# A split attention and expert kernel: order of the prologue, the attention loop and the routing, and the engine of one 16-bit copy

**Trace summary.** One profiled execution on the slowest core, in us unless ns is written; L12 is line 12 of the kernel. 1 busy time (PEld: TensorE's weight loads), 2 busy tenths in 40 slices (PEclk: granted clock), 3 DMA queues, 4 the chain that ended last, 5 costly groups with the idle time before them and its releaser, 6 DMA issues.

```text
span 1052.4 us, 22884 instructions
## 1 busy us (share of the span) xinstructions
PE 962.6 (91%) x8266; PEld 629.9 (60%) x8266; DVE 589.0 (56%) x1093; ACT 530.4 (50%) x946; POOL 484.9 (46%) x414
## 2 busy tenths in 40 slices
PE   5768999999999976779998999999999999999994
PEld 3325555555555544557776767767676766666662
DVE  5925989898987674585564553333333333333331
ACT  4547888888887854744444443322232323232321
POOL 3337777777776653238764501323222222323232
PEclk9877999999999987889999999999999999999998
DMA  9723997899997443549998856666666676676753
GB/s 322 280 54 97 254 273 233 200 290 269 295 245 239 125 131 114 167 128 350 374 356 314 304 150 127 98 108 102 105 103 105 102 106 102 106 104 107 106 83 50
DMA packets 220336, 188.80 MB, mean 179 GB/s; under 512 B 157123, under 2 KB 157638, under 8 KB 220102
## 3 DMA queue, kind: packets, MB, share of 16 engines
q1 hardware_dynamic: 200752, 143.51, 48.9%
q0 software_dynamic: 17792, 42.74, 21.6%
q10 hardware_dynamic: 1686, 1.09, 0.3%
HBM read 61.30 MB, written 91.40 MB: 145 GB/s over the span
## 4 chain that ended last, share of the span: by engine, by line
PE 70%; DVE 14%; ACT 7%; DMA 4%; issue 3%; POOL 1%; SPq 0%; ACTq 0%; DVEq 0%
PE psum L454 61%; PE psum L446 4%; PE psum L1379 2%; ACT arena L738 2%; DMA arena<-in_ffn_w 2%; PE psum L1523 1%; ACT arena L754 1%; DVE arena L1136 1%; PE psum L1382 1%; DVE psum L1149 1%; DVE small L1139 1%; DVE arena L1154 1%; DVE arena L1156 1%; DVE arena L1108 1%; DMA small<-in_bk 1%
## 5 line engine op out<-in xcount | busy, mean ns | idle before, releaser
L454 PE MATMUL psum<-arena 128*128 128x256 f16 (+3 forms) x5496 | 771.8, 302 | 17.1 <-DVE arena L1298 5.8
L454 PEld LDWEIGHTS psum<-arena 128*128 128x128 f16 (+1 forms) x5496 | 474.2, 99 | 282.8 <-issue 24.3
L964 POOL DMA_INDIRECT out<-arena x78 | 121.0, 1551 | 323.3 <-DVE arena L1365 322.9
L826 ACT ACTIVATE arena<-arena 128x512 f32 x78 | 56.2, 721 | 172.2 <-DVE arena L1365 172.2
L1347 DVE CAST arena<-arena 128x512 f16<-128x512 f32 x78 | 33.3, 427 | 163.2 <-ACT arena L811 163.2
L811 ACT ACTIVATE arena<-psum,small 128x256 f32<-128x256 f32 x156 | 65.4, 470 | 114.1 <-PE psum L454 114.1
L1365 DVE SCALAR_TENSOR_TENSOR arena<-psum,arena 128x512 f32<-128x512 f32 x78 | 58.5, 750 | 95.6 <-PE psum L454 95.6
L446 PE MATMUL psum<-small,arena 128*128 128x128 f16 x1104 | 84.3, 228 | 20.1 <-DVE arena L1156 12.4
L446 PEld LDWEIGHTS psum<-small,arena 128*128 128x128 f16 x1104 | 68.2, 102 | 38.2 <-issue 21.3
L850 POOL TENSOR_TENSOR arena<-arena 128x1024 f16<-128x1024 f32 x32 | 68.0, 2126 | 31.7 <-ACT arena L651 31.7
L943 POOL DMA_INDIRECT sorted_rows<-arena x64 | 67.4, 1052 | 18.6 <-issue 9.4
(11 more groups left out here) (159 smaller groups left out, 993.0 us busy)
## 6 DMA issues: line engine op xcount, KB each, us to landing
sorted_rows<-arena SPq DMA_DIRECT2D x26, 804.0 KB, 5.2
arena<-in_ffn_w SPq DMA_DIRECT2D x72, 256.0 KB, 4.3
xrows<-arena SPq DMA_DIRECT2D x32, 512.0 KB, 2.8
arena<-in_x SPq DMA_DIRECT2D x56, 256.0 KB, 3.9
arena<-xrows SPq DMA_DIRECT2D x32, 256.0 KB, 5.7
out<-arena SPq DMA_DIRECT2D x32, 256.0 KB, 5.0
x_parts<-arena SPq DMA_DIRECT2D x24, 256.0 KB, 3.2
arena<-xrows POOLq DMA_DIRECT2D x18, 256.0 KB, 6.1
```

What stands on the lines that cost most here:

```text
L454: last = eng.matmul(dst, lhs(a, k), rhs(c, k), start=(n == 0), stop=(n == 3 * KB - 1))
L826: act.activation(wbias[:, u, :], downb[:, bass.ds(place, 1), :].rearrange("p o n -> p (o n)"), ACT.Copy, scale=slot_meta[:, n % NMETA, u, ...
L964: pool.indirect_dma_start(out=out[:, :], out_offset=bass.IndirectOffsetOnAxis(ap=slot_meta[:, n % NMETA, u, 0:1].bitcast(U32), axis=0), in ...
```

**Timings so far.**

| what | value |
| --- | --- |
| median of 3 runs | 1051.71 us (1051.16 to 1053.81) |
| the profiled execution | 1054.11 us, span 1052.4 us |
| busy, share of span | PE 962.6 us (91%), DVE 589.0 (56%), ACT 530.4 (50%), POOL 484.9 (46%) |
| 30 to 60 us | PE 21.93 busy of 30, granted clock 0.89 |
| 60 to 90 us | PE 20.58 busy of 30, granted clock 0.62 |
| 250 to 300 us | PE 47.04 busy of 50, DVE 45.05, ACT 42.97, clock 1.00 |
| 350 to 400 us | PE 40.77 busy of 50, DVE 33.59, ACT 33.58, clock 0.85 |
| 400 to 450 us | PE 34.80 busy of 50, DVE 24.38, clock 0.85 |
| 450 to 500 us | PE 44.16 busy of 50, DVE 35.79, clock 0.93 |
| 700 to 900 us | PE 200.00 busy of 200, clock 1.00 |

**Reference program.**

```python
q, k, v = split_heads(norm(x) @ Wq.T + bq), split_heads(ctx @ Wk.T + bk), split_heads(ctx @ Wv.T + bv)
s = (q @ k.T * tau + delta) / sqrt(32)
x = x + softmax(s) @ v @ Wo.T + bo
z = norm(x)
shared = silu(z @ sh_up + b1) @ sh_down + b2
top2 = top_k(softmax(z @ gate_w.T), 2)        # weights renormalised to sum 1
x = x + shared + sum(weight_e * (silu(z @ up_e + ub_e) @ down_e + db_e) for e in top2)
```

**Modification.** In the prologue the keys' high and low parts are made in whole 128-partition instructions into a staging tile, and eight transfers place them into the block-diagonal tile, ahead of the transfers that zero a buffer; the vector engine's work is put in another order, and the first row maximum and exponentials come earlier. In the loop ScalarE makes the high part of the normalised output, the gate product and its copy come first in an iteration, and in the last six tiles the turning of the next probabilities, both halves of the scores and ScalarE's weight parts stand ahead of the wait for the output. One load of rows is issued earlier, and the routing is spread over five tiles of the shared layer in place of three. Cut to its core:

```diff
+        k_parts = nT.rearrange("p i h k t -> p (i h k t)").rearrange("p (h b k n) -> p h b k n", h=2, b=B, k=KB)
+        LAST_Q = TILES - KB - 3
...
                 sp.wait_ge(consts_ready, 5)
+                sp.wait_ge(cleared, 2)
+                sp.wait_ge(k_lo, QUADS)
+                for j in range(4):
+                    r = slice(j * DK, (j + 1) * DK)
+                    for h in range(2):
+                        sp.dma_start(kblk[r, h, :, :, j * SK:(j + 1) * SK], k_parts[r, h]).then_inc(kblk_ready, 16)
                 for f in range(FIRST_FILLS):
                     fill(f)
...
                 for n in range(TILES + 1):
                     m = TB + n + 2
+                    if n == TILES - 1:
+                        ...
+                        load_pair(sp, 0)
...
                     act.wait_ge(k_mm, g + 1)
-                    for j in range(4):
-                        r = slice(j * DK, (j + 1) * DK)
-                        act.activation(kblk[r, HI, :, g, j * SK:(j + 1) * SK],
-                                       psum[r, g % 2, 0:B * SK].rearrange("p (b n) -> p b n", b=B),
-                                       ACT.Identity, bias=bk_c[r, g:g + 1])
...
+                    act.activation(k_parts[:, HI, :, g, :], src, ACT.Identity, bias=bk_c[:, g:g + 1])
+                    act.activation(k_f[:, g], src, ACT.Identity, bias=bk_c[:, g:g + 1]).then_inc(k_hi, 1)
...
-                for q in range(KB, KB + 2):
-                    q_out(q, src=first_q_ps[q % 2])
-                    guess_1((TB + q - 3) % 2, q - 3)
-                    x_hi(TB + q - 3)
+                guess_1((TB + 1) % 2, 1)
+                x_hi(TB + 1)
                 exps(0)
+                q_out(KB, src=first_q_ps[0])
+                q_out(KB + 1, src=first_q_ps[1])
+                guess_1((TB + 2) % 2, 2)
+                x_hi(TB + 2)
...
+                def o_high(m):
+                    act.wait_ge(head_steps, 2 * m + 2)
+                    act.wait_ge(oturn_done, m)
+                    act.activation(ohl[:, HI, :].rearrange("p (r j n) -> p r j n", r=PAIRS, j=2), att_o, ACT.Copy
+                                   ).then_inc(ohi_done, 1)
...
                 for n in range(TILES):
+                    q, m = n + KB + 2, TB + n + 3
+                    if n >= 4:
+                        gate_out(n - 4)
                     act.wait_ge(pturn_done, n + 1)
                     act.wait_ge(att_done, n)
                     act.activation(pT, probT_ps, ACT.Copy).then_inc(pT_ready, 1)
-                    if n >= 4:
-                        gate_out(n - 4)
                     if n + 1 < TILES:
                         exps(n + 1)
                     if n >= 1:
                         guess_2(n)
+                    o_high(n)
...
+                    if n > LAST_Q:
+                        weight_parts(n)
                     act.wait_ge(oturn_done, n + 1)
                     act.activation(oT, turn16_ps, ACT.Copy).then_inc(oT_ready, 1)
+                    if n <= LAST_Q:
+                        weight_parts(n)
...
                     dve.wait_ge(k_hi, g + 1)
-                    for j in range(4):
-                        r, c = slice(j * DK, (j + 1) * DK), slice(j * SK, (j + 1) * SK)
-                        ins = dve.tensor_tensor(kblk[r, LO, :, g, c], k_f[r, g], kblk[r, HI, :, g, c], ALU.subtract)
-                    ins.then_inc(kblk_ready, 1)
+                    dve.tensor_tensor(k_parts[:, LO, :, g, :], k_f[:, g], k_parts[:, HI, :, g, :], ALU.subtract
+                                      ).then_inc(k_lo, 1)
...
                 split_values(3)
-                for m in range(TB + 1, TB + 3):
-                    moments(m)
-                    norm(m)
+                moments(TB + 1)
+                norm(TB + 1)
                 dve.wait_ge(xlo_done, TB)
                 max_sub(0)
+                moments(TB + 2)
+                norm(TB + 2)
...
-                    dve.tensor_copy(o_hi, att_o).then_inc(head_steps, 1)
-                    dve.wait_ge(head_steps, 3 * m + 3)
+                    dve.wait_ge(ohi_done, m + 1)
                     dve.tensor_tensor(o_lo, att_o, o_hi, ALU.subtract).then_inc(olo_done, 1)
...
                         up_to = sum_tiles()
+                    elif n == 2:
                         end = start_experts(up_to)
-                    elif n == 2:
-                        weigh()
+                    elif n == 3:
+                        weigh_pairs()
+                    elif n == 4:
+                        weigh_rows()
                         place_pairs(up_to)
-                    elif n == 3:
+                    elif n == 5:
                         place_slots(end)
...
                 for n in range(TILES):
-                    pe.wait_ge(plo_done, n + 1)
-                    pe.wait_ge(pT_ready, n)
-                    transposes(pe, probT_ps, phl[:, n % 2], PAIRS).then_inc(pturn_done, 1)
                     if n >= 4:
                         pe.wait_ge(olo_done, n)
                         gate_product(n - 4)
+                    if n <= LAST_Q + 1:
+                        turn_probs(n)
                     if n >= 1:
                         project_o(n - 1)
...
                     if c < TILES:
-                        pe.wait_ge(q_ready, 4 * (c // 4) + 4)
-                        pe.wait_ge(sub_done, c)
-                        scores(c, (0,))
+                        next_scores(c, (0,) if q < TILES else (0, 1))
...
+                    if n > LAST_Q and n + 1 < TILES:
+                        turn_probs(n + 1)
                     pe.wait_ge(olo_done, n + 1)
...
                     transposes(pe, turn16_ps, ohl, KB).then_inc(oturn_done, 1)
-                    if c < TILES:
-                        scores(c, (1,))
+                    if q < TILES:
+                        next_scores(c, (1,))
```

More of the change, by code:

```diff
@@ L312, in build_program @@
         shared_bias_loaded, x1_biased = sem("shared_bias_loaded"), sem("x1_biased")
-        q_mm, q_hi, q_ready, k_hi = sem("q_mm"), sem("q_hi"), sem("q_ready"), sem("k_hi")
+        q_mm, q_hi, q_ready, k_hi, k_lo = sem("q_mm"), sem("q_hi"), sem("q_ready"), sem("k_hi"), sem("k_lo")
         scores_done, max_done, sub_done, exp_done, plo_done = (
@@ L317, in build_program @@
             sem("pturn_done"), sem("pT_ready"), sem("att_done"), sem("head_steps"))
-        olo_done, oturn_done, oT_ready, proj_done = (
-            sem("olo_done"), sem("oturn_done"), sem("oT_ready"), sem("proj_done"))
+        ohi_done, olo_done, oturn_done, oT_ready, proj_done = (
+            sem("ohi_done"), sem("olo_done"), sem("oturn_done"), sem("oT_ready"), sem("proj_done"))
         xres_loaded = s2("xres_loaded")
@@ L503, in _ @@
                     m = TB + n + 2
+                    if n == TILES - 1:
+                        sp.wait_ge(scores_done, TILES)
+                        sp.wait_ge(q_mm, TILES)
+                        sp.wait_ge(ln1_done, TILES)
+                        sp.wait_ge(xlo_done, TILES)
+                        for k in range(2):
+                            sp.wait_ge(xrow_stored[k], 16 * 2)
+                        load_pair(sp, 0)
                     if m < TILES:
@@ L524, in _ @@
                                                ).then_inc(nT_landed[k % 2], 16)
[L525 to L532, removed]
                     if n >= 1:
@@ L655, in k_out @@
                     act.wait_ge(k_mm, g + 1)
-                    for j in range(4):
-                        r = slice(j * DK, (j + 1) * DK)
-                        act.activation(kblk[r, HI, :, g, j * SK:(j + 1) * SK],
-                                       psum[r, g % 2, 0:B * SK].rearrange("p (b n) -> p b n", b=B),
-                                       ACT.Identity, bias=bk_c[r, g:g + 1])
-                    act.activation(k_f[:, g], psum[:, g % 2, 0:B * SK].rearrange("p (b n) -> p b n", b=B),
-                                   ACT.Identity, bias=bk_c[:, g:g + 1]).then_inc(k_hi, 1)
+                    src = psum[:, g % 2, 0:B * SK].rearrange("p (b n) -> p b n", b=B)
+                    act.activation(k_parts[:, HI, :, g, :], src, ACT.Identity, bias=bk_c[:, g:g + 1])
+                    act.activation(k_f[:, g], src, ACT.Identity, bias=bk_c[:, g:g + 1]).then_inc(k_hi, 1)
                 act.wait_ge(tau_loaded, 64)
-                act.wait_ge(cleared, 2)
                 k_out(0)
@@ L680, in _ @@
                 x_hi(3)
+                first_guess_of(1, HALF, FIRST)
                 x_turned(2)
-                first_guess_of(1, HALF, FIRST)
                 x_turned(3)
@@ L701, in _ @@
                 act.wait_ge(vblk_ready, B)
-                act.wait_ge(kblk_ready, KB)
+                act.wait_ge(kblk_ready, 16 * 8)
                 act.wait_ge(w_split, 2)
@@ L733, in shared_silu, with weight_parts @@
                     ins.then_inc(silu_done, 1)
[L735 to L738, removed]
-                    if n >= 4:
```

(115 more changed lines are left out.)

**Outcome.** The kernel needs nearly the same time, 0.29% less.

The changed kernel takes 1048.34 us (median of 20 runs, 1044.11 to 1053.88) against 1051.72 us before (20 runs): a ratio of 0.9971, with a 95% interval of 0.9957 to 0.9985. That is faster by 3.4 us, where 24 were forecast. The profiled execution took 1051.57 us, with a span of 1049.8 us.

A forecast was written before the change was run, and what follows sets the result against it. It took the three changed stretches to be bound by chains through several engines, not by PE's columns: 1052 - 10 + 1 - 15 - 3, some 1025 us, put at 1028 for a lower clock, with a range of 1013 to 1044.

The forecast's parts named there:

- Prologue, 10 us less: Before the first attention product: four whole key subtractions leave about 2.5 of 9.7 us, first exponentials come earlier; 10 us off.
- Steady tiles, 1 us more: Loop: handoff to ScalarE's copy adds 0.2 to 0.3 us, half counting; gate copy returns about 0.1; 1 us over 22 tiles.
- The way to a slower kernel that had been named: Steady tiles: ScalarE's copy behind its exponentials delays the vector engine 1.5 us in 26 tiles, 1062 us; slower 0.06.
- Last six tiles, 15 us less: Last six tiles: turns, second scores and weight parts moved into the output wait; 9.5 to 10 us a tile, 15 less.
- One round of 12.49 us: Last six tiles: the round before the change, from the turning at 381.38 to that at 393.87 us.
- The row of 1.82 us: Last six tiles: 1.82 us of probability turns and second scores within one round, to move into the output wait.
- Routing, 3 us less: Shared layer: spreading the routing fills part of PE's gaps between 400 and 500 us; 3 us less, some perhaps lost again.
- The reservation that a lower clock may eat some: Shorter tail: a lower clock may eat some gain, so the likeliest time is 1028 us, not some 1025.

The follow-up runs named there:

- the variants: Six kernels, each the changed kernel with one edit or two of them together; medians from 1038.07 to 1049.20 us.

**Why the prediction was wrong.**

The prediction was 1028 us (1013 to 1044), the measured time 1048.34 us, 0.9971 of before. The main cause is one step in the last six tiles: ScalarE's two weight conversions were moved ahead of its copy of the turned attention output, onto the chain that sets the round. With these two conversions alone put back behind the copy, the kernel takes 1038.07 us, 10.3 us less than the changed kernel (0.9872 of before, 0.9827 to 0.9918, four runs). The forecast had 15 us less for the last tiles, and in the profiled runs five of their rounds took 5.7 us more; these 20.7 us are about the whole miss.

- **Prologue, 10 us less: the total right, the split not.** The key parts take 3.26 us on the vector engine in place of 9.7 (2.5 had been expected), and the first attention product starts at 75.72 us in place of 85.29. In the variants, which all have the same prologue, it started between 76.35 and 78.7 us. But the forecast gave the key parts most of the 10 us, and the first scores start only 2.7 us earlier (56.62 in place of 59.35). The rest comes behind them, where the first exponentials, no longer behind two query copies and a norm, start at 61.47 us in place of 77.01. That the parts add up to 10 is partly luck, and no run has the prologue put back. One wait of the kind that failed in the last tiles stands here as well: TensorE idles 8.41 us ahead of the first product for ScalarE's copy of the probabilities, which starts at 73.81 us, right behind two conversions of output weights (70.22 to 73.91 us). No run moved those.
- **Steady tiles, 1 us more: right.** A tile takes 10.49 us in place of 10.46, 0.7 us over 22 tiles. The copy itself was mis-sized: 0.78 us had been taken from another instruction of the same shape, and it took 0.58. The Trainium skill, "ScalarE: Activation LUTs", section "What ACT_TABLE_LOAD costs", gives an activation without pointer operands 186 ns and 0.833 ns per element of a row, which makes an estimate of 0.61 us for 512; the trace agrees within 0.03 us. With the vector engine making this part again the kernel took 1049.20 us: no difference shows. The way to a slower kernel that had been named, this copy holding the vector engine up by 1.5 us a tile, did not occur.
- **Last six tiles, 15 us less: here it failed.** The step was that ScalarE's weight parts, moved "into the wait for the output", cost nothing, so that a round of 12.49 us falls to 9.5 to 10. In that order ScalarE's wait is not for the output: it is for the vector engine's second norm, which comes only after the output is ready to be copied. The output was turned at 388.56 us, the norm arrived at 389.1, and the norm's high part and the weight parts then ran until 390.69 while TensorE idled for 2.91 us. After that idle time its twelve matmuls of the projection took 4.19 us in place of 2.76. So the five rounds from the attention product of tile 26 to that of tile 31 rose from 55.72 to 61.40 us, instead of falling to about 48. With the weight parts behind the copy they took 48.20 us, at a granted clock of 1.00 and 9.6 us each, which is the round that had been forecast; the other moves in these tiles were thus worth what was expected of a round, without the weight parts that the forecast had counted in.
- **The base of that term was too high as well.** One round of 12.49 us was taken for all six, but before the five rounds averaged 55.72 / 5 = 11.1 us (9.95 to 12.65). Even with the better order these rounds give 7.5 us and not 15, so the kernel with the weight parts behind the copy still ends 10 us above the forecast. The row of 1.82 us that was read as the probability turns and the second scores holds the turns alone; the scores are another 1.82 us, from 382.41 to 384.23.
- **ScalarE's queue keeps program order.** In the trace a copy whose input was ready stood behind three instructions, one of them blocked for 2.03 us. The Trainium skill, "TensorE: Matmul & The Clock Gate", section "Architectural detail: the array is 16× 32×32, not 1× 128×128", says that the scalar and vector engines' queues are strictly first in, first out; the trace agrees.
- **Routing, 3 us less: not borne out.** The idle gaps of TensorE between 440 and 500 us were read as time to be filled. With the routing steps put back to the first three tiles the kernel took 1048.74 us: the scatter started 6.7 us earlier and the end did not move. From the last copy of the gate values to the end, variants with and without the spreading took the same within 1.1 us.
- **The reservation that a lower clock may eat some** of the gain came true, but as an effect of the order and not as a loss of its own. The five rounds of the changed kernel had granted clocks of 0.69 to 0.88, but the kernel before had 0.72 and 0.73 in two of its own, and with the weight parts behind the copy the clock was 1.00.

The sum in the profiled runs: 9.6 us gained at the first attention product, 10.2 at the product of tile 26, 4.5 left at that of tile 31, 5.9 at the last copy of the gate values, which ends the attention stage, and 2.6 at the end. Behind that last copy this profiled run took another 620 us (1049.8 - 429.9), where the kernel before and all six variants took 616.6 to 617.7, four of them with the same code there; the last 3 us may thus belong to that one run, and nothing isolated them. The earlier load of rows and the gate product at the head of a tile were not isolated either.

**What to carry to other kernels.**

Work moved into a wait of an in-order engine is free only if that wait ends last on that engine: look in the timeline at what the instruction ahead waits for, and whether the input of the work that now stands behind is there earlier. Where a chain passes through TensorE, 1 us of delay ahead of a block of matmuls can cost more than 1 us: here 1.04 us of conversions cost 2.47 us a round, 1.43 of it in matmuls that ran at a lower clock. And a term that is multiplied by a count needs the mean over all of its rounds, not the one that happened to be in the window.

**What the runs showed of the hardware.**

The same twelve matmuls (128x512) took 2.76 us after idle times of 1.13 and 0.83 us in a round (granted clock 1.00, full speed, 2.4 GHz), 4.19 us after one of 2.91 us (0.88 over that round), and 5.28 us, 440 ns each, in a round where TensorE had idled for 3.18 us ahead of the turnings (0.61 over the round, most of it at 1.2 GHz). In the kernel before they took 3.61 us in a round with an idle time of 2.00 us (0.72 over that round), so one gap of 2.00 us went with a lower clock as well. The Trainium skill, "TensorE: Matmul & The Clock Gate", section "Wait — 56ns, not 53.3ns?", gives 426.7 ns from start to start at the low clock and 215.7 ns at the full one for 512 columns; the runs lie close to both, at 440 and 230 ns.

A handoff of half a job from the vector engine to ScalarE and back was cheap: from the start of the scaling (L1166 in the changed kernel) to the end of the subtraction a steady tile took 2.29 us, against 2.15 with the copy on the vector engine itself.
